# Ternary weights made two chunks ahead, and a quantisation ladder moved to one engine

**Profiler page.** The page is one execution under the profiler, slowest core; times in us unless marked ns, Lnnn a source line. Parts: engine busy times, 40 slices in busy tenths (PEclk is TensorE's granted clock), DMA queues, the critical chain, the costliest instruction groups (busy, mean ns, idle before and its releaser), DMA issues.

```text
span 3466.1 us, 16760 instructions; the slowest of 8 cores (3448.3 to 3466.1 us)
## 1 busy us (share of the span) xinstructions
PE 978.7 (28%) x3428; PEld 348.5 (10%) x3428; DVE 1527.4 (44%) x1172; ACT 1007.7 (29%) x700; POOL 261.0 (8%) x196
## 2 busy tenths in 40 slices
PE   2743164442210034445440010001001010016445
PEld 0100021111000011112110000000000000002111
DVE  1001323444457743333332136677677676760111
ACT  1122332344311111111110005545545645530000
POOL 0000010000000011111113420000000000000000
PEclk9865586676555567777775555555555555558888
DMA  6752011000000011111103420001001011018666
GB/s 216 264 189 109 19 37 37 19 19 19 24 0 0 0 41 57 55 55 55 61 37 103 145 85 30 30 30 61 30 34 58 30 43 49 30 61 263 215 231 224
DMA packets 70709, 265.58 MB, mean 77 GB/s; under 512 B 7504, under 2 KB 7888, under 8 KB 64208
## 3 DMA queue, kind: packets, MB, share of 16 engines
q1 hardware_dynamic: 35744, 155.20, 13.0%
q0 software_dynamic: 18304, 67.12, 5.6%
q10 hardware_dynamic: 16560, 42.19, 3.8%
HBM read 214.15 MB, written 50.33 MB: 76 GB/s over the span
## 4 chain that ended last, share of the span: by engine, by line
DVE 40%; PE 17%; DMA 15%; ACT 14%; issue 7%; POOL 5%; DVEq 2%; ACTq 1%; SPq 0%; POOLq 0%
DVE X L100 17%; DVE Hh L100 11%; PE PB L1051 8%; DVE SC L100 6%; ACT X L100 5%; PE PB L734 4%; DMA RB<-w2qsp 4%; ACT Hh L100 4%; DMA SC<-w2T 3%; ACT SC L100 3%; POOL W1Q L100 2%; PE PB L1305 2%; POOL X L100 2%; DVE M L100 2%; DMA w2qsp<-X 2%
## 5 line engine op out<-in xcount | busy, mean ns | idle before, releaser
L1051 PE MATMUL PB<-Hh,W1Q 128*128 128x512 bf16 x1024 | 290.3, 453 | 523.2 <-POOLq L56 523.2
L100 ACT ACTIVATE X<-X 128x2048 bf16<-128x2048 bf16 (+1 forms) x136 | 287.0, 2111 | 404.7 <-DVEq L56 398.1
L100 DVE SCALAR_TENSOR_TENSOR X<-X 128x2048 bf16<-128x2048 bf16 (+1 forms) x136 | 345.9, 2543 | 128.3 <-ACTq L56 90.2
L100 DVE SCALAR_TENSOR_TENSOR Hh<-Hh 128x2048 bf16<-128x2048 bf16 (+1 forms) x128 | 327.5, 2559 | 137.0 <-ACTq L56 100.5
L100 DVE TENSOR_TENSOR SC<-PB,BS 128x512 f32<-128x512 f32 x160 | 110.7, 692 | 604.4 <-PE PB L1051 326.1
L100 ACT ACTIVATE Hh<-Hh 128x2048 bf16<-128x2048 bf16 (+1 forms) x128 | 271.7, 2123 | 230.5 <-DVEq L56 223.3
L734 PE MATMUL PB<-Hh,WSB 128*128 128x512 bf16 x768 | 192.5, 418 | 241.5 <-POOLq L56 131.3
L100 ACT ACTIVATE X<-SC,CPF 128x512 bf16<-128x512 f32 x128 | 92.4, 722 | 493.3 <-DVEq L56 493.0
L1265 PE MATMUL PB<-Hh,M 128*128 128x512 bf16 x128 | 47.4, 552 | 488.8 <-DVEq L56 488.8
L1051 PEld LDWEIGHTS PB<-Hh,W1Q 128*128 128x128 bf16 x1024 | 112.8, 112 | 700.4 <-issue 624.2
L1265 PE MATMUL PB<-X,RB 128*128 128x512 bf16 x128 | 45.7, 536 | 450.9 <-DVEq L56 450.9
(11 more groups left out here) (164 smaller groups left out, 1385.8 us busy)
## 6 DMA issues: line engine op xcount, KB each, us to landing
X<-h1qsp SPq DMA_DIRECT2D x96, 512.0 KB, 6.3
SC<-w1T POOLq DMA_DIRECT2D x32, 512.0 KB, 6.1
WSTG<-w1T SPq DMA_DIRECT2D x32, 512.0 KB, 3.3
h1sp<-X POOLq DMA_DIRECT2D x32, 512.0 KB, 2.9
WSTG<-w2T SPq DMA_DIRECT2D x8, 2048.0 KB, 7.9
WSTG<-wmodT SPq DMA_DIRECT2D x6, 2048.0 KB, 11.7
SC<-wmodT SPq DMA_DIRECT2D x12, 1024.0 KB, 10.2
M<-w2qsp ACTq DMA_DIRECT2D x48, 256.0 KB, 7.1
```

The lines of the kernel that those rows point to most:

```text
L100: ins = f(*a, **k)
L1051: E.matmul(PB[jp][:, :], w1q[pp][:, k * 128:(k + 1) * 128], ntile(Hh, k, j), start=(k == 0), stop=(k == KC - 1)),
```

**Old kernel.**

| | before |
|---|---|
| time, median of 2 runs (lowest to highest) | 3468.51 us (3463.79 to 3473.23) |
| time of the profiled execution | 3468.35 us |
| span of its slowest core | 3466.1 us |
| TensorE (PE) busy | 978.7 us, 28% |
| VectorE (DVE) busy | 1527.4 us, 44% |
| ScalarE (ACT) busy | 1007.7 us, 29% |
| GpSimd (POOL) busy | 261.0 us, 8% |
| chain that ended last, by engine | DVE 40%, PE 17%, DMA 15%, ACT 14%, issue 7%, POOL 5% |
| FFN1 matmuls (L1051), 1024 of them | 290.3 us busy, 523.2 us idle before, ended by GpSimd's queue |

**Task.**

```python
def bitlinear(x, W, b):
    w_scale = jnp.clip(jnp.mean(jnp.abs(W)), EPS, None)
    Wq = _ste(W, jnp.clip(jnp.round(W / w_scale), -1.0, 1.0) * w_scale)
    x_scale = jnp.clip(jnp.max(jnp.abs(x), axis=-1, keepdims=True), EPS, None)
    xq = _ste(x, jnp.clip(jnp.round(x * (QB / x_scale)), -QB - 1.0, QB) * (x_scale / QB))
    return jnp.einsum('bnd,hd->bnh', xq, Wq) + b
h = bitlinear(x, W1, b1)                 # 1024 -> 4096
h = jax.nn.gelu(h, approximate=False)
return bitlinear(h, W2, b2)              # 4096 -> 1024
```

**Change tried.** In FFN1 the ternary step of a chunk becomes a function, called two chunks ahead of the matmuls that use it. There are four weight buffers for two, and two pairs of comparison buffers for one. In FFN2 the ladder's sign-and-subtract over two halves becomes a compare-and-multiply and a subtract over the whole pair, both on VectorE (`lad_dve2`), and the next pair's load, scaling, absolute value and sign (`emit_uact`) are put into the queues ahead of the ladder.

```diff
@@ -1005,15 +1005,17 @@
         p.on("gpsimd", lambda E, v=p.cnt["sTAP"]: E.wait_ge(sems["sTAP"], v))
 
     w1stage = [WSTG[:, i * 1024:(i + 1) * 1024] for i in range(4)]
-    w1q = [W1Q[:, 0:1024], W1Q[:, 1024:2048]]
-    tern_pos = SC[1][:, 0:1024]
-    tern_neg = SC[1][:, 1024:2048]
-    tern_dvs = []
+    w1q = [W1Q[:, 0:1024], W1Q[:, 1024:2048], RB[:, 0:1024], RB[:, 1024:2048]]
+    tern_st = [(SC[1][:, 0:1024], SC[1][:, 1024:2048]),
+               (SC[3][:, 0:1024], SC[3][:, 1024:2048])]
+    tern_dvs = {}
+    tern_pl = {}
+    hc_mm = {}
     gelu_acs = []
     ffn1_evacs = []
     spill_sps = []
-    for hc in range(HC):
-        pp = hc % 2
+
+    def emit_tern(hc):
         sp4 = hc % 4
         wv = []
         if hc >= 4:
@@ -1022,38 +1024,52 @@
         p.on("sync", lambda E, hc=hc, sp4=sp4: E.dma_start(
             out=w1stage[sp4], in_=w1T[hc]), wait=wv, inc=(sw1, 16))
         w1n = p.cnt[sw1]
-
-        def tern_ts(E, hc=hc, sp4=sp4):
-            E.tensor_scalar(tern_pos, w1stage[sp4], WS1i[:, 0:1], 0.5,
+        tp_, tn_ = tern_st[hc % 2]
+
+        def tern_ts(E, sp4=sp4, tp_=tp_, tn_=tn_):
+            E.tensor_scalar(tp_, w1stage[sp4], WS1i[:, 0:1], 0.5,
                             ALU.mult, ALU.is_ge)
-            return E.tensor_scalar(tern_neg, w1stage[sp4], WS1n[:, 0:1], 0.5,
+            return E.tensor_scalar(tn_, w1stage[sp4], WS1n[:, 0:1], 0.5,
                                    ALU.mult, ALU.is_ge)
         tw = [(sw1, w1n)]
-        if hc >= 1:
-            tw += [tern_dvs[hc - 1]]
+        if hc >= 2:
+            tw += [("sPL", tern_pl[hc - 2])]
         p.on("vector", tern_ts, wait=tw, inc=("sDV", 1))
-        p.on("gpsimd", lambda E, pp=pp: E.tensor_tensor(
-            w1q[pp], tern_pos, tern_neg, ALU.subtract),
-            wait=[("sDV", p.cnt["sDV"])], inc=("sPL", 1))
-        tern_dvs.append(("sPL", p.cnt["sPL"]))
+        subw = [("sDV", p.cnt["sDV"])]
+        if hc >= 4:
+            subw += [("sMM", hc_mm[hc - 4])]
+        elif hc >= 2:
+            subw += [("sDV", xq_done)]
+        p.on("gpsimd", lambda E, hc=hc, tp_=tp_, tn_=tn_: E.tensor_tensor(
+            w1q[hc % 4], tp_, tn_, ALU.subtract),
+            wait=subw, inc=("sPL", 1))
+        tern_pl[hc] = p.cnt["sPL"]
+        tern_dvs[hc] = ("sPL", p.cnt["sPL"])
+
+    emit_tern(0)
+    emit_tern(1)
+    for hc in range(HC):
+        if hc + 2 < HC:
+            emit_tern(hc + 2)
         for j in range(NNT):
             jp = j % 2
             gidx = hc * NNT + j
             for k in range(KC):
                 wv = []
                 if k == 0:
-                    wv = [tern_dvs[-1]]
+                    wv = [tern_dvs[hc]]
                     if gidx == 0:
                         wv += [("sDV", xq_done)]
                     if gidx >= 2:
                         wv += [("sDV", ffn1_evacs[gidx - 2])]
-                p.on("tensor", lambda E, hc=hc, j=j, k=k, jp=jp, pp=pp:
+                p.on("tensor", lambda E, hc=hc, j=j, k=k, jp=jp:
                      E.matmul(PB[jp][:, :],
-                              w1q[pp][:, k * 128:(k + 1) * 128],
+                              w1q[hc % 4][:, k * 128:(k + 1) * 128],
                               ntile(Hh, k, j),
                               start=(k == 0), stop=(k == KC - 1)),
                      wait=wv, inc=("sMM", 1) if k == KC - 1 else None)
             mmn = p.cnt["sMM"]
+            hc_mm[hc] = mmn
             p.on("vector", lambda E, j=j, jp=jp: E.tensor_tensor(
                 SC[2][:, j * 512:(j + 1) * 512], PB[jp][:, :],
                 BS1[:, j * 512:(j + 1) * 512], ALU.mult),
@@ -1163,7 +1179,17 @@
     H1Q2 = [XS(0, 2048), XS(2048, 4096), XS(4096, 6144), XS(6144, 8192)]
     W2R = [M1[:, 0:1024], M1[:, 1024:2048], RB[:, 0:1024], RB[:, 1024:2048]]
 
-    LBITS2 = (64.0, 32.0, 16.0, 8.0, 4.0, 2.0, 1.0)
+    def lad_dve2(E, pf):
+        E.tensor_scalar(FIN[pf], FIN[pf], 128.0, None, ALU.add)
+        E.tensor_scalar(FRHO[pf], FIN[pf], -127.5, None, ALU.add)
+        for bit in (64.0, 32.0, 16.0, 8.0, 4.0, 2.0, 1.0):
+            E.tensor_scalar(FUU[pf], FRHO[pf], bit, bit,
+                            ALU.is_ge, ALU.mult)
+            E.tensor_tensor(FRHO[pf], FRHO[pf], FUU[pf], ALU.subtract)
+        E.scalar_tensor_tensor(FUU[pf], FRHO[pf], -1.0, FIN[pf],
+                               ALU.mult, ALU.add)
+        return E.scalar_tensor_tensor(FIN[pf], FUU[pf], -127.5,
+                                      FSG[pf], ALU.add, ALU.mult)
 
     prev_evac_dv = 0
     bank_free_dv = 0
@@ -1217,36 +1243,10 @@
             emit_uact(0)
             for pr in range(NPAIR):
                 pf = pr % 2
-                FINf, FUUf, FRHOf, FSGf = FIN[pf], FUU[pf], FRHO[pf], FSG[pf]
-                hs = lambda t, i: t[:, i * 2048:(i + 1) * 2048]
-                p.on("vector", lambda E, FINf=FINf, FRHOf=FRHOf: (
-                    E.tensor_scalar(FINf, FINf, 128.0, None, ALU.add),
-                    E.tensor_scalar(FRHOf, FINf, -191.5, None, ALU.add))[-1],
+                if pr + 1 < NPAIR:
+                    emit_uact(pr + 1)
+                p.on("vector", lambda E, pf=pf: lad_dve2(E, pf),
                      wait=[("sAC", uacts[pr])], inc=("sDV", 1))
-                tdv = [p.cnt["sDV"], p.cnt["sDV"]]
-                for ki, bit in enumerate(LBITS2):
-                    if ki == 3 and pr + 1 < NPAIR:
-                        emit_uact(pr + 1)
-                    for i in (0, 1):
-                        p.on("scalar", lambda E, i=i, FUUf=FUUf,
-                             FRHOf=FRHOf, hs=hs: E.activation(
-                                 hs(FUUf, i), hs(FRHOf, i), AF.Sign),
-                             wait=[("sDV", tdv[i])], inc=("sAC", 1))
-                        sac = p.cnt["sAC"]
-                        p.on("vector", lambda E, i=i, bit=bit, FUUf=FUUf,
-                             FRHOf=FRHOf, hs=hs: E.scalar_tensor_tensor(
-                                 hs(FRHOf, i), hs(FUUf, i), -bit / 2,
-                                 hs(FRHOf, i), ALU.mult, ALU.add),
-                             wait=[("sAC", sac)], inc=("sDV", 1))
-                        tdv[i] = p.cnt["sDV"]
-                sac_last = p.cnt["sAC"]
-                p.on("vector", lambda E, FINf=FINf, FUUf=FUUf, FRHOf=FRHOf,
-                     FSGf=FSGf: (
-                         E.scalar_tensor_tensor(FUUf, FRHOf, -1.0, FINf,
-                                                ALU.mult, ALU.add),
-                         E.scalar_tensor_tensor(FINf, FUUf, -128.0, FSGf,
-                                                ALU.add, ALU.mult))[-1],
-                     wait=[("sAC", sac_last)], inc=("sDV", 1))
                 lad_vals[(0, pr)] = p.cnt["sDV"]
                 sh1 = "sH1a" if pf == 0 else "sH1b"
                 p.on("gpsimd", lambda E, pr=pr, pf=pf: E.dma_start(
```

**Estimate beforehand.** The prediction took serial chains to bound both changed stages, FFN1 and the FFN2 ladder. From 3468 us it took 220 for FFN1 and 185 for the ladder, giving 3063; it forecast 3060 us, range 3015 to 3115.

**After the run.** The edit saved 10.0% of the run time.

| | before | after |
|---|---|---|
| time, median (lowest to highest) | 3469.66 us (3463.71 to 3479.53), 8 runs | 3122.53 us (3111.66 to 3133.83), 9 runs |
| ratio to before, 95% interval | 1 | 0.8999 (0.8983 to 0.9015) |
| span of the slowest core in the profiled execution | 3466.1 us | 3110.1 us |
| FFN1: first matmul to first load of W2 | 597.0 us | 430.9 us |
| FFN2 ladder: first ladder operation to the first bank emptied after the last pair | 1015.0 us | 830.7 us |

The change took 347 us off the time. In the two profiled executions, whose spans differ by 356.0 us, the two stages that it touches are 166.1 us and 184.3 us shorter, from the times at which their first and last instructions start.

A forecast was written before the change was run, and what follows sets the result against it.

The forecast's parts named there:

- what FFN1 saves: FFN1: taking GpSimd's subtraction off the chain saves 6.8 us on each of 32 chunks, 220 us.
- VectorE's order: FFN1: maximum, minimum and comparisons, 6.8 us, then emptying the bank, 0.7, and two groups of 1.72 stay: 11.3 us.
- 19.3 us: FFN1 chunk before the change: 9.65 us of matmuls and 9.67 us of idle TensorE.
- 12.5 us: FFN1 chunk after the change, taken between 11.3 and some 14.5 us, as the idle time shrinks but stays.
- the parts that the prediction names: FFN1 chunk at the faster clock: VectorE's 6.8 us, 0.7 to empty the bank, two groups of 1.72; given as 11.3.
- the sum: FFN2 ladder: a pair takes 52 us against 63.6, over 16 pairs some 185 us saved.
- VectorE's bare wait: FFN2 ladder: the next scaling, queued ahead of the ladder, waits for its load; 11.5 us per pair become bare.
- Its prices: FFN2 ladder, per bit: a compare at 1.28 us and a subtract at about 2.45, an upper bound; seven bits 26 us.
- The other side: FFN2 ladder: compare and subtract at 4.5 us each, a pair some 89 us, total about 3650; slower by over 2%: 0.01.

**Why the prediction came close and still missed.**

**What the change did.** It took 347 us off, 3469.66 to 3122.53 us, from two separate places. With only the FFN1 half the kernel took 3298.93 us (171 us off), with only the ladder half 3286.95 us (183 us off). The prediction was 3060 us, 62 us too low, and 54 of these are one term, what FFN1 saves.

**FFN1: the mechanism was right, the size was not.** The prediction said that GpSimd's subtraction leaves the chain, that VectorE's order (maximum, minimum, comparisons, then the emptying of the bank) stays, and that a chunk goes from 19.3 to 12.5 us, 220 us over 32 chunks. The trace shows that chain: TensorE's wait of 9.67 us for GpSimd is gone, and 4.51 us of wait for VectorE to empty a bank are left. The stage became 166.1 us shorter, 5.2 us per chunk and not 6.8. The step that failed is this size, at both ends of the difference:

- 19.3 us was read off a single chunk. The stage of 597.0 us gives 18.7 us per chunk, 21 us less over 32. TensorE's idle time hardly varies, but the time of the matmuls behind it does: in the second half of the stage it alternates from chunk to chunk between some 8.5 and 9.6 us. The prediction's chunk, with 9.65, was one of the long ones. Two neighbours of the kernel before, in its timeline:

```profile
1804.46 9.66 PE L1051 MATMUL PB<-Hh,W1Q 128*128 128x512 bf16 x32 [9.67 <-POOLq L56]
1823.79 8.54 PE L1051 MATMUL PB<-Hh,W1Q 128*128 128x512 bf16 x32 [9.67 <-POOLq L56]
```

- 12.5 us was a guess between 11.3 us at the full clock and 14.5 us at half, on the ground that the idle time shrinks but stays; the stage of 430.9 us gives 13.5, which costs 31 us over 32. The granted clock in one chunk of the changed kernel (stretch: length, busy time of PE, PEld, DVE, ACT and POOL with instructions, granted clock, DMA share, GB/s):

```profile
1563.02:1566.64 3.62, 3.62 (x17) 1.47 (x15) 1.94 (x3) 0.72 (x1) 0.57 (x1) 1.00 0.00 0
1566.64:1571.14 4.50, 0.00 (x0) 0.03 (x1) 3.40 (x4) 0.00 (x0) 0.89 (x1) 0.74 0.29 117
1571.14:1574.89 3.75, 3.75 (x9) 1.29 (x10) 0.69 (x1) 1.44 (x2) 1.45 (x1) 0.50 0.29 82
1574.89:1577.13 2.24, 2.19 (x9) 0.98 (x9) 0.69 (x1) 0.72 (x1) 0.00 (x0) 0.84 0.27 97
1577.13:1580.40 3.27, 3.27 (x15) 1.27 (x13) 1.93 (x3) 0.72 (x1) 0.57 (x1) 1.00 0.00 0
```

TensorE is at 1.00 (2.4 GHz) when it stops, idles 4.5 us, and comes back at 0.50 (1.2 GHz) for 3.75 us and 0.84 for the next 2.24, just for the two groups that VectorE then waits for. The two groups that run at 1.00 are those that VectorE's other work hides anyway. So the saved idle time did not bring the clock back: it was halved (9.67 to 4.51 us), and the clock still fell. With 16 matmuls without use put into that idle time, VectorE's order unchanged, the granted clock stayed at 1.00 and the stage went from 430.9 to 371.4 us, 11.6 us per chunk: the lowered clock costs 59.5 us of the stage. The whole kernel took 3074.77 us with them, 48 us less. At the full clock the 11.3 us were nearly right, though the parts that the prediction names (6.8, 0.7 and twice 1.72) add up to 10.9.

Of the clock gate the Trainium skill, "TensorE: Matmul & The Clock Gate", section "What's actually happening", says that "the default state is throttled, and activity releases the throttle". The trace agrees: the granted clock after the wait is 0.50, and 1.00 again once matmuls have followed one another.

**The ladder: the mechanism was right, and the sum fits so closely by luck, as two errors cancel.** The prediction said that a pair falls from 63.6 us to 52, of which 11.5 are VectorE's bare wait for the next pair's load, 185 us over 16 pairs; the stage shows 184.3. Its prices held: the compare over 4096 elements was put at 1.28 us and took 1.23, the subtract was bounded by 2.45 us and took 2.29. For 2048 elements, the Trainium skill, "VectorE: DVE Perf Modes", section "Side-by-side: where the cycles go for N=2048 bf16", gives 1224 ns at two results per cycle and 693 ns at four; the trace agrees, with 1225 ns for the product of two tiles and 694 ns for the operations with constants, of 2048 elements. The prediction's 11.5 us of bare wait ahead of the next pair's scaling became 12.8 on average, mostly as the load is issued 6.3 us after the pair and not the 5.6 that were read off one row: 18 us too little over 14. But it came 14 times and not 16, since the first two pairs have free buffers: 23 us too much.

What lies behind the 184 us is a larger gain, half of it given back. Without the waits a pair takes about 40.7 us (14 steps of 53.45 us less 12.76 us of wait) where it took 63.4 (1015.0 / 16): 22.7 us, 363 us over 16 pairs. Of that, 12.2 us per pair are waits for ScalarE that are gone (198.5 us before, 4.0 after), and some 10.6 us are seven bits at 3.73 us in place of 14 half-wide turns at 2.62 us. The new place of the scaling gives back 14 waits of 12.8 us, 179 us. With the same operations and the scaling put behind the third bit, where it stood before, the kernel took 2945.63 us, 177 us less than the changed kernel: the wait comes from the order.

**The other side.** The way in which the time could have risen, compare and subtract at the 4.5 us of the last two operations, did not come: the last two, which take a scalar and two tensors at once, still take 4.43 us each, the compare and the subtract 1.23 and 2.29.

**What to carry to other kernels.**

Price work behind a wait of TensorE at the clock that the profile grants after such a wait, and do not count on the clock to return because the wait is shorter: here it still fell in 4.5 us and stayed at 1.00 with 1.05 us; a per-stage mean is a safer start for the sum than one chunk of the timeline. On an engine that works in order, an operation that waits for a load belongs behind enough work that does not need it: here the first two operations and three bits, 13.8 us of work, hid the 12.8 us that the same engine otherwise spent standing. Splitting a wide operation that is slow per element into two faster ones paid: one scalar_tensor_tensor over 4096 elements takes 4.43 us, a tensor_scalar and a tensor_tensor together 3.52.

**What the runs showed of the hardware that was not expected.**

- An idle time of 4.5 us cost TensorE its clock chunk after chunk (0.50 over the next 3.75 us in the chunk above, 0.50 to 0.62 in seven others that were read), while with 1.05 us of idle per chunk it was granted 1.00 over 368 us of FFN1, and 0.98 to 1.00 on the other seven cores, which did the same work:

```profile
1244.00:1612.00 368.00, 332.31 (x1514) 145.94 (x1512) 211.81 (x253) 93.67 (x129) 89.36 (x63) 1.00 0.23 85
```

- 496 matmuls without use (16 for each of 31 chunks) made the stage 59.5 us shorter in the profiled execution.
